# Query and key projection by tokens, expert tiles taken one at a time, and weighted-sum blocks of 512 columns on every other beat

## The edit

- Front: the projection gives queries and keys with tokens on the partitions (four products of 256 columns a chunk) in place of two products of 512 columns each for q and k, one with turned weights. VectorE turns them there, by a table of 64 values a partition in place of 2,048 (rope_sb), GpSimd adds, and eight transposes bring them back (member "rt"). The upper-half stacks of group 0 come from DRAM and no longer from TensorE. The members of group 0 stand in another order.
- Attention: the eight blocks of 256 columns below the diagonal are four of 512, at beats 10, 12, 14 and 16.
- Experts: a tile is taken alone, its even and odd experts summed apart and then added. The first eight tiles stand earlier in group 7. The third second-norm runs among the last exponentials, and the fourth moves from ScalarE to VectorE.

```diff
-    hi = [[(HI, j, a, a + 256)] for j in range(4) for a in (0, 256)]
+    hi = [[(HI, j, 0, CHUNK)] for j in range(4)]
...
-PV_AT = {4: 0, 5: 1, 6: 2, 7: 3, 9: 4, 10: 5, 11: 6, 12: 7, 13: 8, 14: 9, 15: 10, 16: 11, 17: 12}
-PV_NEXT = {0: 13, 1: 14, 2: 15}
+PV_AT = {4: 0, 5: 1, 6: 2, 7: 3, 10: 4, 12: 5, 14: 6, 16: 7, 17: 8}
+PV_NEXT = {0: 9, 1: 10, 2: 11}
...
-BEFORE = [("small",), ("mod",), ("x", 0), ("q", 0), ("x", 1), ("k", 0), ("v", 0), ("q", 1), ("gates",), ("k", 1), ("v", 1)]
-BEFORE += [("sel", LO, pair, ten) for pair in range(2) for ten in range(2)]
+BEFORE = [("small",), ("mod",), ("x", 0), ("qk", 0), ("x", 1), ("v", 0), ("qk", 1), ("gates",), ("rt", 0), ("v", 1), ("rt", 1)]
+BEFORE += [("sel", pair, ten) for pair in range(2) for ten in range(2)]
 BEFORE += [("unit", 0, n) for n in range(NLO)]
-BEFORE += [("sel", HI, pair, ten) for pair in range(2) for ten in range(2)]
-BEFORE += [("x", 2), ("unit", 0, 5), ("unit", 0, 6), ("q", 2), ("k", 2), ("mx", 0, LO), ("unit", 0, 7), ("v", 2), ("unit", 0, 8),
-           ("x", 3), ("unit", 0, 9), ("unit", 0, 10)]
-GAP = [("unit", 0, 16), ("unit", 0, 17), ("q", 3), ("k", 3), ("unit", 1, 0), ("v", 3), ("unit", 1, 1), ("mx", 0, HI), ("unit", 1, 2),
-       ("sums", 0, LO), ("unit", 1, 3), ("unit", 1, 4)]
-GAP_PV = {("unit", 0, 16): 0, ("unit", 0, 17): 1, ("q", 3): 2, ("unit", 1, 0): 3}
-STAGES = ("heads", "wo", "xt", "scores", "choice", "bias")
-STAGES_AT = {(4, 2): ("heads", 0), (4, 4): ("wo", 0), (4, 11): ("xt", 0), (4, 12): ("scores", 0), (4, 14): ("choice", 0), (4, 16): ("bias", 0),
-             (5, 2): ("heads", 1), (5, 4): ("wo", 1), (5, 11): ("xt", 1), (5, 12): ("scores", 1), (5, 14): ("choice", 1), (5, 16): ("bias", 1),
-             (7, 12): ("heads", 2), (7, 13): ("wo", 2),
-             (7, 2): ("y", 0, 0), (7, 3): ("y", 0, 1), (7, 6): ("y", 0, 2), (7, 7): ("y", 0, 3),
-             (7, 8): ("y", 1, 0), (7, 9): ("y", 1, 1), (7, 14): ("y", 1, 2), (7, 15): ("y", 1, 3)}
-AFTER = [("xt", 2), ("scores", 2), ("choice", 2), ("bias", 2), ("sums", LAST, HI), ("y", 2, 0), ("heads", 3), ("wo", 3), ("y", 2, 1), ("y", 2, 2), ("y", 2, 3),
-         ("xt", 3), ("scores", 3), ("y", 3, 2), ("choice", 3), ("y", 3, 3), ("bias", 3), ("y", 3, 0), ("y", 3, 1)]
+BEFORE += [("x", 2), ("qk", 2), ("mx", 0, LO), ("unit", 0, 5), ("unit", 0, 6), ("rt", 2), ("unit", 0, 7), ("v", 2), ("unit", 0, 8)]
+GAP = [("unit", 0, 14), ("unit", 0, 15), ("x", 3), ("unit", 0, 16), ("unit", 0, 17), ("qk", 3), ("unit", 1, 0), ("unit", 1, 1), ("mx", 0, HI), ("v", 3),
+       ("unit", 1, 2), ("rt", 3), ("sums", 0, LO), ("unit", 1, 3), ("unit", 1, 4)]
+GAP_PV = {("unit", 0, 14): 0, ("x", 3): 1, ("unit", 0, 16): 2, ("unit", 1, 0): 3}
...
+             (7, 0): [("y", 0, 0)], (7, 1): [("y", 0, 1)], (7, 3): [("y", 0, 2)], (7, 5): [("y", 0, 3)], (7, 7): [("y", 1, 0)], (7, 9): [("y", 1, 1)],
+             (7, 11): [("heads", 2)], (7, 12): [("y", 1, 2), ("wo", 2)], (7, 15): [("y", 1, 3)], (7, 17): [("xt", 2)]}
+AFTER = [("scores", 2), ("pv", 9), ("pv", 10), ("choice", 2), ("pv", 11), ("bias", 2), ("sums", LAST, HI), ("y0", 2, 0), ("heads", 3), ("y", 2, 0),
+         ("wo", 3), ("y", 2, 2), ("y", 2, 1), ("xt", 3), ("scores", 3), ("y", 2, 3), ("choice", 3), ("y", 3, 2), ("bias", 3), ("y", 3, 0), ("y", 3, 3), ("y", 3, 1)]
+SUMS_AFTER = [("unit", 5, 8), ("unit", 6, 8)]
+MOMENTS_AFTER = [("unit", 5, 10), ("unit", 6, 10)]
+NORM_AT = {4: 18, 5: 18, 7: 30}
...
+             ("x", 2): (6,), ("qk", 2): (4, 5), ("rt", 2): (4, 5), ("v", 2): (6,), ("mx", 0, LO): (6,),
+             ("x", 3): (6,), ("qk", 3): (4, 5), ("rt", 3): (4, 5), ("v", 3): (6,), ("mx", 0, HI): (6,),
+             ("sums", LAST, HI): (4,), ("heads", 3): (5,), ("wo", 3): (6,), ("xt", 3): (4,), ("scores", 3): (7,), ("choice", 3): (6,), ("bias", 3): (7,),
+             ("y", 3, 2): (4, 5)}
...
             store_parts(0)
-            sp.wait_ge(const_done, 4)
+            store_parts(1)
+            load_stacks(0, HI)
+            load_maxima(0, LO)
             load_stacks(1, LO)
-            load_maxima(0, LO)
-            store_parts(1)
             load_stacks(1, HI)
...
-            def projection(c, ten):
-
-                m = (("q", c), ("k", c))[ten]
+            def projection(c):
+
+                m = ("qk", c)
                 claim(m)
                 pe.wait_ge(*taken(("x", c)))
                 if c == 0:
                     pe.wait_ge(wqk_in, 32)
-                    pe.wait_ge(wturn_ready, 2)
-                pe.matmul(bank(BANKS[m][0]), wqkv[:, D * ten:D * ten + D], ht[c % 2][:], start=True, stop=True)
-                pe.matmul(bank(BANKS[m][1]), wturn[:, D * ten:D * ten + D], ht[c % 2][:], start=True, stop=True).then_inc(filled, 1)
+                if c == 3:
+                    pe.wait_ge(p_ready, NFLO)
+                for t in range(CT):
+                    last = pe.matmul(bank(BANKS[m][t // 2])[:, 2 * D * (t % 2):2 * D * (t % 2 + 1)], ht[c % 2][:, P * t:P * t + P],
+                                     wqkv[:, 0:2 * D], start=True, stop=True)
+                    if t == 1:
+                        last.then_inc(qk_half, 1)
+                last.then_inc(filled, 1)
...
+            def rotated_transposes(c):
+                m = ("rt", c)
+                claim(m)
+                pe.wait_ge(added, 2 * c + 2)
+                for ten in range(2):
+                    for t in range(CT):
+                        last = pe.transpose(bank(BANKS[m][ten])[:, P * t:P * t + P], roped[:, t, D * ten:D * ten + D], ident[:])
+                last.then_inc(filled, 1)
...
+                if u == 0 and n in (0, NFLO):
+                    for kind in ("rt", "v"):
+                        pe.wait_ge(*taken((kind, 3 if n else 2)))
...
-                act.wait_ge(added, 2 * c + ten + 1)
+                act.wait_ge(*full(("rt", c)))
                 if c >= 2:
                     act.wait_ge(parts_out[c - 2], 16 * 6)
-                nc.scalar.copy(parts[:, c % 2, ten, 0, :], roped[:, ten, :]).then_inc(part1, 1)
+                nc.scalar.copy(parts[:, c % 2, ten, 0, :], bank(BANKS[("rt", c)][ten])).then_inc(part1, 1)
...
-            for pair in range(2):
-                for ten in range(2):
-                    copy_stack(HI, pair, ten)
...
                         if n == NFLO:
+                            modulated_first(3)
                             copy_sums(0, LO)
+                            copy_max(0, HI)
+                            first_part(3, 0)
+                            first_part(3, 1)
                             copy_values(3)
-                            copy_max(0, HI)
...
-            for t in range(CT):
-                second_norm(2, t)
-            modulated(2)
+            copy_choice(2)
             copy_sums(LAST, HI)
-            copy_choice(2)
+            copy_heads(3)
             scaled_outputs(2, 0)
-            copy_heads(3)
             scaled_outputs(2, 1)
-            for t in range(CT):
-                second_norm(3, t)
             modulated(3)
+            copy_choice(3)
             scaled_outputs(3, 2)
-            copy_choice(3)
             scaled_outputs(3, 3)
...
-            def turn(c, ten):
-
-                m = (("q", c), ("k", c))[ten]
-                dve.wait_ge(*full(m))
...
-                cols = slice(CHUNK * (c % 2), CHUNK * (c % 2) + CHUNK)
-                nc.vector.tensor_tensor(mcos[:, ten, :], bank(BANKS[m][0]), rope_sb[:, 0, cols], ALU.mult)
-                nc.vector.tensor_tensor(msin[:, ten, :], bank(BANKS[m][1]), rope_sb[:, 1, cols], ALU.mult).then_inc(dve_took, 1)
-
-            def add_turned(c, ten):
-                dve.wait_ge(*taken((("q", c), ("k", c))[ten]))
-                nc.vector.tensor_tensor(roped[:, ten, :], mcos[:, ten, :], msin[:, ten, :], ALU.add).then_inc(added, 1)
-
-            def first_rest(c, ten):
-                dve.wait_ge(part1, 2 * c + ten + 1)
-                if c:
-                    dve.wait_ge(part3, 2 * (c - 1) + ten + 1)
-                nc.vector.tensor_tensor(resid[:, ten, :], roped[:, ten, :], parts[:, c % 2, ten, 0, :], ALU.subtract).then_inc(res1, 1)
...
+            def rotate(c):
+                tile0, m = CT * (c % 2), ("qk", c)
+                if c == 0:
+                    dve.wait_ge(rope_in, 16)
+                for h in range(2):
+                    if h:
+                        dve.wait_ge(*full(m))
+                    else:
+                        dve.wait_ge(qk_half, c + 1)
+                    if c:
+                        dve.wait_ge(added, 2 * (c - 1) + h + 1)
+                    cos, sin = [rope_sb[:, w, tile0 + 2 * h:tile0 + 2 * h + 2, :] for w in range(2)]
+                    both = bank(BANKS[m][h]).rearrange("p (t h d) -> p t h d", t=2, d=DK)
+                    turned = rot_b[:, h, :, :].rearrange("p t (h d) -> p t h d", d=DK)
+                    nc.vector.tensor_tensor(rot_a[:, h, :, :].rearrange("p t (h d) -> p t h d", d=DK), both,
```

(161 more changed lines are left out.)

157 lines of the change are left out of this document (76 added, 81 removed).

## The computation

```python
mod = (silu(c) @ wmod).reshape(2, 6, 1, 128)        # sa, ca, ga, sb, cb, gb
h = layernorm(x) * (1 + ca) + sa
q, k, v = h @ Wq, h @ Wk, h @ Wv                     # 16 heads of 8
q, k = rope(q), rope(k)
attn = softmax(causal(q @ k.T / sqrt(8)))
x = x + ga * ((attn @ v) @ Wo)                       # |ga| at least 0.25
h = layernorm(x) * (1 + cb) + sb
idx = argmax(h @ sign(tile_sigs).T)                  # one of 8 experts a token
x = x + gb * (h @ W[idx] + b[idx])                   # |gb| at least 0.25
```

## The kernel as it stood

| what | value |
|---|---|
| time, median of 3 | 381.09 us |
| the profiled execution: its time / its span | 380.52 / 378.8 us |
| mean granted TensorE clock | 0.895 |
| TensorE busy | 304.5 us (80%) |
| VectorE busy | 246.5 us (65%) |
| ScalarE busy | 214.8 us (57%) |
| GpSimd busy | 121.2 us (32%) |
| chain that ended last, by engine | PE 51%, DVE 23%, ACT 7%, issue 7%, POOL 6%, DMA 3% |

### One profiled run, no edit

How to read it: one execution, slowest core, us unless ns; L and a number is a source line. 1 busy time by engine, 2 the same in 40 slices (tenths; PEclk the granted TensorE clock), 3 DMA queues, 4 the chain that set the end, 5 groups by cost and what they waited for, 6 DMA issues and landing times.

```text
span 378.8 us, 7083 instructions
## 1 busy us (share of the span) xinstructions
PE 304.5 (80%) x2598; PEld 122.0 (32%) x2614; DVE 246.5 (65%) x427; ACT 214.8 (57%) x439; POOL 121.2 (32%) x234
## 2 busy tenths in 40 slices
PE   3986876948989889989878987898998776987762
PEld 2441332411333332333333432333333221443330
DVE  4577358685888778888797877687861445242444
ACT  4544427127577677877768674867782323552540
POOL 4571126134148154252350034005121100120723
PEclk9985588975999999999999996999998688976997
DMA  7451023040150110200200110011000000000000
GB/s 220 127 180 32 2 89 120 2 167 3 43 192 21 43 45 3 66 21 4 84 2 3 44 45 0 3 43 44 3 3 1 2 28 0 3 28 0 0 29 29
DMA packets 20326, 16.80 MB, mean 44 GB/s; under 512 B 2458, under 2 KB 19652, under 8 KB 20292
## 3 DMA queue, kind: packets, MB, share of 16 engines
q1 hardware_dynamic: 20144, 15.95, 13.4%
q10 hardware_dynamic: 148, 0.39, 0.3%
HBM read 8.80 MB, written 7.34 MB: 43 GB/s over the span
## 4 chain that ended last, share of the span: by engine, by line
PE 51%; DVE 23%; ACT 7%; issue 7%; POOL 6%; DMA 3%; SPq 1%; DVEq 0%; ACTq 0%; POOLq 0%
PE pv L558 14%; DVE pmax L945 11%; PE ring L500 8%; PE ring L617 8%; PE st L538 7%; DVE x L1002 5%; POOL prob L1135 3%; PE ring L506 3%; ACT prob L743 3%; DMA x_sb<-in_L_attn_x 2%; PE ring L567 2%; ACT prob L783 2%; PE ring L457 1%; ACT xh L688 1%; PE ring L610 1%
## 5 line engine op out<-in xcount | busy, mean ns | idle before, releaser
L743 ACT ACTIVATE prob<-st 128x512 f32<-128x512 f32 x288 | 157.3, 598 | 82.3 <-PE st L538 81.3
L945 DVE TENSOR_REDUCE pmax<-ring 128x2 f32<-128x1024 f32 (+2 forms) x144 | 171.3, 1220 | 47.3 <-PE ring L500 46.3
L558 PE MATMUL pv<-prob,vg 128*32 128x256 f32 (+2 forms) x1152 | 94.4, 412 | 1.2
L1135 POOL TENSOR_SCALAR_AFFINE_SELECT prob<-prob 128x512 f32<-128x512 f32 x64 | 39.6, 638 | 166.5 <-ACT prob L743 166.4
L500 PE MATMUL ring<-ks,qs 48*128 48x128 bf16 (+2 forms) x640 | 60.3, 278 | 17.4 <-DVE pmax L945 14.9
L538 PE MATMUL st<-qs,ks 51*128 51x512 bf16 (+3 forms) x384 | 65.5, 342 | 4.5 <-ACT prob L743 4.4
L1002 DVE SCALAR_TENSOR_TENSOR x<-ring,onehot,x 128x128 f32<-128x128 f32 x96 | 25.9, 343 | 32.8 <-PE ring L617 32.8
L500 PEld LDWEIGHTS ring<-ks,qs 48*128 48x128 bf16 x640 | 21.3, 96 | 68.1 <-issue 34.2
L558 PEld LDWEIGHTS pv<-prob,vg 128*32 128x32 f32 x1152 | 24.7, 111 | 38.5 <-issue 27.6
L617 PE MATMUL ring<-wffn_g,h2t 128*128 128x512 f32 x56 | 32.0, 707 | 3.2 <-DVE x L1002 2.7
L538 PEld LDWEIGHTS st<-qs,ks 51*128 51x128 bf16 x384 | 21.9, 96 | 26.0 <-ACT prob L743 14.1
(11 more groups left out here) (151 smaller groups left out, 263.5 us busy)
## 6 DMA issues: line engine op xcount, KB each, us to landing
parts_dram<-parts SPq DMA_DIRECT2D x8, 384.0 KB, 2.9
qs<-parts_dram SPq DMA_DIRECT2D x28, 96.0 KB, 2.1
ks<-parts_dram SPq DMA_DIRECT2D x28, 96.0 KB, 2.2
parts_dram<-parts SPq DMA_DIRECT2D x8, 256.0 KB, 2.8
x_sb<-in_L_attn_x SPq DMA_DIRECT2D x4, 256.0 KB, 5.9
rope_sb<-in_rope SPq DMA_DIRECT2D x2, 512.0 KB, 6.9
parts_dram<-parts SPq DMA_DIRECT2D x8, 128.0 KB, 2.6
out_x<-x SPq DMA_DIRECT2D x3, 256.0 KB, 2.3
```

The costliest lines, as they stand in the source:

```text
L558: last = pe.matmul(pv[VW * s:VW * s + VW, a:z], vg[par][:, j, s, :], prob[:, f % PB, col + a - off:col + z - off], start=(b in (0, NBLO)), ...
L743: nc.scalar.activation(prob[:, n % PB, :], st[:, n % SB, :], ACT.Exp, scale=SCALE).then_inc(p_ready, 1)
L945: nc.vector.tensor_reduce(dst, src, AX_X, ALU.max).then_inc(dve_took, 1)
L1135: nc.gpsimd.affine_select(out=d, in_=d, compare_op=ALU.is_ge, fill=0.0, base=0, pattern=[[0, GH], [1, P]], channel_multiplier=-1).then_inc ...
```

## Expected

TensorE was taken to bound the middle groups, VectorE's row maxima second, with hops between engines in front and dependent steps at the end. 381.1 - 3 (blocks) - 4 (front) - 3.5 (end) = 370.6 us; predicted 371, range 362 to 380.

## Timing with the edit

Run time went down by 8.4%.

The changed kernel takes 349.23 us (median of 4 runs, 346.43 to 353.09) against 380.88 us beside it: a ratio of 0.916, 95% interval 0.908 to 0.923. That is 31.7 us less. The forecast was 371 us, with 362 to 380 as its range, so the way was right and the gain forecast was a third of the one measured.

What follows compares the result with a forecast made beforehand.

Steps and rivals of the forecast that it cites:

- Front: First 60 us: token layout saves about 2 us a chunk, upper stacks leave TensorE, new waits cost; net 4 us less.
- the last pair: End: the last pair of expert tiles, 3.71 us, becomes a single tile of nine steps, about 2.4 us.
- Blocks of 512 columns: Middle groups: 0.99 us replaces 1.14 us; 4.6 us less TensorE time over eight groups, of which 3 us counted.
- The feared price of the new hand-overs: Front: products, GpSimd adds, transposes, copy and DRAM round trip become longer than what they replace; part of the 384 us case.
- End: End: third normalisation and transposes move behind the last exponentials, last tile pair becomes a single tile; net 3.5 us less.
- The strongest way to the other side: Front hand-overs too long while 1 us blocks let the exponentials run dry: 384 us; chance of slower 0.16.

## Review

### Why the prediction was right in its direction and wrong in its size

**Main cause, missed.** The forecast gave the single taking of the expert tiles a value only at the end of the kernel, 1.3 us for the last pair, and nothing in group 7. But eight of the twelve tiles that VectorE takes stand there, between score fills and weighted sums, and that is where the time went. A pair keeps its four ring banks until the multiply-adds of both tiles are done. TensorE works in order, so when the next ring member asks for a bank it stands still, and all score fills behind it too. Before, VectorE's steps for a pair were on the chain three times with 3.72 us, and TensorE itself idled 1.57, 2.69 and 2.91 us for them. Three expert products there also ran at a lower clock, taking 3.08, 3.61 and 3.55 us on the chain in place of 1.9, together 4.5 us. One tile at a time frees its two banks while the next product writes the other two.

Shown by runs: with single tiles alone the kernel before took 363.5 us in place of 378.8, and its group 7 took 33.4 us in place of 48.4, although VectorE does nine steps a tile in place of eight. In that stretch (windows of 48 and 34 us) TensorE was idle 9.1 us before and 2.9 us then, and busy 38.9 and 31.1 us with nearly the same products. With pairs put back in group 7 of the changed kernel, at the old beats, it took 358.6 us by the mean, and with single tiles at those beats 352.3; from the upper copy of group 5 to the last weighted sums 73.3 and 64.6 us. So the taking is worth 15 us, about half of the 31.7, as measured on the kernel before with all its tiles, and 6 to 9 us as measured on the changed one, where only group 7's eight tiles were put back. The new places of the tiles gave 0.6 us (64.1 against 64.6).

The page before showed the waits: TensorE's transposes of the sums (L567) and its expert products (L617) were idle 4.5 and 2.7 us behind VectorE's expert steps (L1002). The prediction looked at the steps' length and not at what they held.

The Trainium skill, Perfetto Trace Analysis, section Matmuls, says that independent groups should rotate through different PSUM banks so that the evacuation of one overlaps the matmuls of the next. The traces agree: four banks held by one pair leave nothing to rotate to (3.72 us on VectorE on the chain), and with two and two the products follow at 1.9 us.

**The clock.** The granted clock was 0.69 from 293 to 304 us and 0.84 from 304 to 315 us before, which are mixtures of the two levels 1.2 GHz (0.50) and 2.4 GHz (1.00), and 1.00 through group 7 of the changed kernel and of the kernel with single tiles alone. Single tiles do not always bring 1.00: in group 7 of the changed kernel it was 0.95 with the tiles at the old beats, and 0.88 with blocks of 256 columns. In the kernel before, TensorE had idled 1.57 and 2.69 us for the pairs in those stretches. The first slow product (at 286.7 us, 3.08 us) follows a wait of 1.46 us for GpSimd and comes ahead of any pair; the run with single tiles has the same wait ahead of the same product and takes 1.9 us for it. No tile had been taken by then in either, so these 1.2 us are no effect of the taking, and not every fall is explained. The Trainium skill, TensorE: Matmul & The Clock Gate, section What's actually happening, describes these two levels, set by how busy the array has been; the rows agree as to the levels, and no run here isolates the cause of a single fall.

**Blocks of 512 columns: price right, place and size wrong.** The forecast was 3 us less over all eight groups. (Its sum for TensorE alone was 4.6 us, where 32 pairs at 0.15 us are 4.8.) The block's own price was right, 0.99 us. Groups 1 to 3 became 2.5 us shorter, but with the blocks split again they took 79.1 us, no more than with the wide ones (79.7, the same in three executions). TensorE's spared time became longer waits for the row maxima (4.2 to 7.3 us) and exponentials (4.8 to 6.5 us) from 112 to 300 us. What left these groups instead is a wait that the forecast did not read. GpSimd split the row maxima of the upper half only after the last mask of the group before, and TensorE idled for it; so the waits of the kernel before from 112 to 300 us:

```profile
PE ring L524 <- POOL msp L1124: 8.2, 6, 1.5
```

That is 8.2 us in six waits, 1.5 us the longest; 4.0 us of it, in three waits, lie in groups 1 to 3. With single tiles alone, the wait stayed at 8.2 us and groups 1 to 3 took 83.7 us. After the change the split stands ahead of the last masks and the wait is gone, also in the run with narrow blocks. That the move is the cause is argued from these traces; no run moved it alone. The wide blocks do pay later, and in total twice the forecast: without them the changed kernel takes 354.7 us by the mean in place of 348.3. In the profiled executions most of the difference lies in group 7 (36.6 against 32.6 us), where no row maxima stand in the way. The last 16 us of it had a granted clock of 0.72, so how much is the blocks' price and how much the clock is open.

**Front: right in direction, half the size.** The forecast was 4 us less; the first score fill came 11.4 us earlier and group 0's upper sums 9.7 us. (In two more executions with this front they came at 99.2 and 104.3 us, in place of 101.2, against 110.8 and 110.9 with the old one.) The forecast counted 2 us less TensorE work for each chunk, as the gain of the layout. For chunk 2 it was 0.3 us: the projection took 6.02 us on the chain before (2.08, 1.71, 1.36 and 0.87), 3.75 us after, and the eight transposes 1.94 us at the lower clock of that stretch. The forecast had read 3.79 us for the queries with their turned copy, and its gain of 2 us needs the same for the keys; those took 2.23 us right behind, at a higher clock. The layout gained by waits instead. The third parts of chunk 1 were ready at 31.7 us in place of 38.5, as VectorE no longer does their remainders between row maxima, and with the stacks on TensorE in both kernels chunk 2's transposes ended at 39.7 us in place of 43.6. VectorE also began to turn chunk 0 at 13.0 us in place of 15.6: before, it idled 3.69 us for the input of a later chunk, which was issued behind the rope table of 1 MB, and with the table of 64 KB that wait is gone. Neither the forecast nor a run of its own has this. The feared price of the new hand-overs stayed covered (TensorE idled 1.83 us for GpSimd's adds): the first row-maximum unit began at 27.7 us, against 29.6 before and 27.7 with the old layout and only the stacks from DRAM. Two halves carry it. With only the stacks of the upper half loaded from DRAM, and chunk 2's projections moved ahead of the sixth row-maximum unit, the kernel before had its first fill 4.7 us earlier; with only the layout (the changed kernel with the stacks on TensorE again) it was 6.4 us earlier. In whole times they are less clean: the route alone brought 2.6 us by the medians, and taking it out of the changed kernel cost 8 us by the means (356.3 against 348.3) and 10 us by the ratios to the kernel before that ran beside each (0.941 and 0.916). Why it is worth more with the layout than without was not isolated. What became of the 2.1 us that the route alone won at the first fill (4.7) and did not keep in the whole time (2.6) is open.

**End: right in kind, too large.** The forecast was 3.5 us less (its own terms, 2.4 and 1.3 us, make 3.7); 1.6 came after the last weighted sums. The third norm and its transposes did move away, from 2.4 us in one piece to 2.0 us on the chain (three pieces of the norm among the exponentials, 0.48, 0.49 and 0.40 us, then 0.63 us of transposes), and this counts in group 7. The last tile took 2.8 us where 2.4 was reckoned. And the new order of the end brought its own wait: TensorE idled 5.1 us for the fourth norm, whose power stood on GpSimd behind the sums of a scaled tile. With the old order and single tiles the end took 33.6 us, 3.0 us less than before, where the forecast gave the taking 1.3. The full change took 35.0 us, and 35.2 to 36.3 in three more executions with that order, so the new order of the end gave back 1.4 us or more.

The strongest way to the other side, long hand-overs in the front and starved exponentials, did not come about: ScalarE's idle time ahead of the exponentials fell from 82.3 to 68.1 us, and the front shortened.

### What to carry to other kernels

When a group of work items holds several accumulation banks, ask which instruction of the in-order engine wants the next bank, and what stands behind it: the price is not the steps of the taker but the standing of all that follows, and here slower products on top of it. Count a change of how results are taken at every place where it acts, not only at the end of the kernel. And where a stretch is shared by two engines near their limits (TensorE 90% and VectorE 85% busy in groups 1 to 3), time spared on one of them turns into waits until a stretch comes in which the other is free.

### What the runs showed that was not expected

- Same products, same beats: with pairs an expert product took up to 3.61 us on the chain, with single tiles 1.91 us each time. TensorE's waits for the pairs were 7.2 us in all, and without them group 7 became 15.0 us shorter.
- Fewer and wider blocks left TensorE less busy (72.3 us in 80 us, against 73.8 us in 79 us with narrow ones) at the same pace of groups 1 to 3, and yet the whole kernel with wide blocks had the higher mean clock, 0.915 against 0.892 in the profiled executions (0.902 to 0.934 over four runs against 0.875 to 0.897 over six).
- The same front gave different times: group 0's upper sums were copied at 99.2, 101.2 and 104.3 us in three kernels whose front is identical, with a granted clock of 0.67 from 60 to 90 us in the last of them. Differences of 3 us in the front need more than one execution.
